# Spreading q and k to the stacked rows by TensorE, heads in pairs

## The edit

All 16 heads get resident stacks, two heads to a column block, 64 rows each (high, high, low and a zero block). A 0/1 matrix `select` made by POOL, multiplied with the packed halves, sends each row to its stacked places; ACT and DVE copy the results from PSUM. Steps go through two heads at a time, and two scores, one for each head, are issued together from rows 0 to 63 and 64 to 127. The stores and loads of q and k are gone; the queue has the 16 strips and behind them the small loads. The copies that fill `k_pad` go from ACT to POOL, and the values use banks 5 and 6.

```diff
-        q_stack = sb("q_stack", [P, 2, GROUP, SEQ], F32R)
-        k_stack = sb("k_stack", [P, 2, GROUP, SEQ], F32R)
+        q_stack = sb("q_stack", [P, PAIRS, SEQ], F32R)
+        k_stack = sb("k_stack", [P, PAIRS, SEQ], F32R)
+        select = sb("select", [P, 4, P], F32R)
...
+        VALUE_BANKS = (5, 6)
+        STACK_BANKS = ((0, 1, 2, 7), (0, 1, 2, 7), (2, 7, 3, 4), (2, 7, 3, 4))
...
             sp.wait_ge(bias_stored, 16)
-            load_first_strip(slice(STRIP - SEQ, STRIP), first_strip_end)
-            store_first(1)
-            load_stack(sp, 0, 0)
-            load_stack(sp, 1, 0)
...
-            load_strip(8)
+            for h in range(HEADS):
+                load_strip(h)
             s.load_second(sp)
-            for h in range(9, 12):
-                load_strip(h)
-            for which in range(2):
-                load_stack(sp, which, 3)
-            for h in range(12, HEADS):
-                load_strip(h)
...
# ACT
+            def copy_stacks(b):
+                for j in (0, 2):
+                    act.wait_ge(stack_ps, 4 * b + j + 1)
+                    act.activation(stack_of(b)[:, j, :], ps[:, STACK_BANKS[b][j], :], ACT.Copy).then_inc(stack_act, 1)
+
+            high_half(0)
+            high_half(1)
+            copy_stacks(0)
+            high_half(2)
+            copy_stacks(1)
+            high_half(3)
+            copy_stacks(2)
             copy_values(0)
...
+            copy_stacks(3)
             copy_values(1)
...
# TensorE
+            def stack_rows(b):
+
+                m, half = b, 2 * (b // 2)
+                pe.wait_ge(lo_done, m + 1)
+                if b >= 1:
+
+                    pe.wait_ge(stack_act, 2 * b)
+                    pe.wait_ge(stack_dve, 2 * b)
+                for part in range(2):
+                    for j in range(4):
+                        mine = slice(2 * HD * j, 2 * HD * (j + 1))
+                        mm = pe.matmul(ps[:, STACK_BANKS[b][j], :], select[mine, 2 * (b % 2) + part, :], qk_half[mine, m, part, :],
+                                       start=(part == 0), stop=(part == 1))
+                        if part == 1:
+                            mm.then_inc(stack_ps, 1)
+
+            def scores(u):
+
+                p, t, a = u // PAIR_UNITS, (u % PAIR_UNITS) // 2, u % 2
+                rows_of = slice(64 * a, 64 * a + 64)
+                pe.matmul(ps[:, SCORE_BANKS[u % len(SCORE_BANKS)], :], q_stack[rows_of, p, t * P:(t + 1) * P],
+                          k_stack[rows_of, p, :], start=True, stop=True).then_inc(scored, 1)
+
             def at_step(step):
...
+                if 2 <= step < UNITS and step % 2 == 0:
+                    if step == 2:
+
+                        pe.wait_ge(stack_act, 8)
+                        pe.wait_ge(stack_dve, 8)
+                    if step + 1 >= len(SCORE_BANKS):
+                        pe.wait_ge(s.maxed, step + 2 - len(SCORE_BANKS))
+                    scores(step)
+                    scores(step + 1)
...
-            for m in range(4):
-                qk_products(m)
-
+            qk_products(0)
+            qk_products(1)
             pe.wait_ge(bias_line, 1)
-            for t in range(TT - 1):
-                v_products(t)
-            for step in range(END):
+            pe.wait_ge(select_done, 4)
+            stack_rows(0)
+            qk_products(2)
+            stack_rows(1)
+            qk_products(3)
+
+            pe.wait_ge(stack_act, 4)
+            pe.wait_ge(stack_dve, 4)
+            scores(0)
+            scores(1)
+            stack_rows(2)
+            v_products(0)
+            v_products(1)
+            stack_rows(3)
+            v_products(2)
+            v_products(3)
+            for step in range(2, END):
                 at_step(step)
...
# DVE: bias and maximum of a unit
-                    h, t = step // TT, step % TT
+                    h, t = 2 * (step // PAIR_UNITS) + step % 2, (step % PAIR_UNITS) // 2
...
+            low_half(0)
+            low_half(1)
+            copy_stacks(0)
+            low_half(2)
+            copy_stacks(1)
+            low_half(3)
+            copy_stacks(2)
+            at_step(0)
+            at_step(1)
+            copy_stacks(3)
+            for step in range(2, END):
                 at_step(step)
```

More of the change, by code:

```diff
@@ L36 @@
 UNITS = HEADS * TT
+PAIRS = HEADS // 2
+PAIR_UNITS = 2 * TT
 VW = 32
@@ L63, in build_layer @@
     bias_dram = nc.dram_tensor("scratch_bias", (HEADS, 2 * SEQ), F32, kind="Internal")
-    qk_dram = nc.dram_tensor("scratch_qk", (2, 2, GROUPS, GROUP * HD, SEQ), F32, kind="Internal").ap()
     with ExitStack() as whole:
@@ L67, in build_layer @@
                         wg, bg, b1, b2)
-        attention = attention_part(nc, whole, shared, x, w_qkv_t, w_proj_t, b_proj, rel_table, onehot, bias_dram,
-                                   qk_dram)
+        attention = attention_part(nc, whole, shared, x, w_qkv_t, w_proj_t, b_proj, rel_table, onehot, bias_dram)
         mixing = mixing_part(nc, whole, shared, w_exp, out)
@@ L97, in _, with attention_part @@
             mixing[4](dve)
-def attention_part(nc, sems, s, x, w_qkv_t, w_proj_t, b_proj, rel_table, onehot, bias_dram, qk_dram):
+def attention_part(nc, sems, s, x, w_qkv_t, w_proj_t, b_proj, rel_table, onehot, bias_dram):
     ps, ident, x2 = s.ps, s.ident, s.x2
@@ L114, in attention_part @@
         strip = sb("strip", [P, STRIPS, STRIP])
-        q_stack = sb("q_stack", [P, 2, GROUP, SEQ], F32R)
-        k_stack = sb("k_stack", [P, 2, GROUP, SEQ], F32R)
+        q_stack = sb("q_stack", [P, PAIRS, SEQ], F32R)
+        k_stack = sb("k_stack", [P, PAIRS, SEQ], F32R)
+        select = sb("select", [P, 4, P], F32R)
+        rows_of_head = sb("rows_of_head", [P, 2, HD])
         qk_half = sb("qk_half", [P, 4, 2, SEQ], F32R)
@@ L148, in attention_part @@
         bias_stored = signal("bias_stored")
-        first_strip_end = signal("first_strip_end")
         strip_loaded = [signal(f"strip_loaded{i}") for i in range(STRIPS)]
-        stack_zero = signal("stack_zero")
+        picks_done = signal("picks_done")
+        select_zero, select_done = signal("select_zero"), signal("select_done")
         x_loaded = [signal(f"x_loaded{t}") for t in range(TT)]
@@ L162, in attention_part @@
         lo_done = signal("lo_done")
-        hi_stored = [signal(f"{name}_hi_stored") for name in "qk"]
-        qk_stored = [[signal(f"{name}_stored{g}") for g in range(GROUPS)] for name in "qk"]
+        stack_ps, stack_act, stack_dve = signal("stack_ps"), signal("stack_act"), signal("stack_dve")
         v_ps = signal("v_ps")
         v_done = signal("v_done")
-        stacks_loaded = [signal(f"stacks_loaded{i}") for i in range(2)]
         scored = signal("scored")
@@ L191, in attention_part @@
         QK_BANKS = (3, 4, 5, 6)
-        VALUE_BANKS = (QK_BANKS[0], OUT_BANK)
+        VALUE_BANKS = (5, 6)
+        STACK_BANKS = ((0, 1, 2, 7), (0, 1, 2, 7), (2, 7, 3, 4), (2, 7, 3, 4))
+        Q_HIGH, Q_LOW, K_HIGH, K_LOW = range(4)
+        HIGH_BLOCKS, LOW_BLOCKS = (slice(0, 2), slice(1, 3)), (slice(2, 3), slice(0, 1))
         WARM_UP = 10
@@ L198, in projected, with stack_of @@
             return tiles_reversed(bank) if m % 2 == 0 else bank.rearrange("p (t q) -> p t q", t=TT)
[L200 to L218, removed]
+        def stack_of(b):
+            return (q_stack, k_stack)[b % 2][:, 4 * (b // 2):4 * (b // 2) + 4, :]
         def sync(sp):
@@ L232, in load_strip @@
                 if h >= STRIPS:
-                    sp.wait_ge(s.maxed, TT * (h - STRIPS + 1))
+                    sp.wait_ge(s.maxed, PAIR_UNITS * ((h - STRIPS) // 2 + 1))
                 sp.dma_start(strip[:, h % STRIPS, :], bass.AP(tensor=bias_dram, offset=h * 2 * SEQ,
                                                              ap=[[1, P], [1, STRIP]])).then_inc(strip_loaded[h % STRIPS], 16)
[L237 to L255, removed]
@@ L257, in sync @@
-            store_first(0)
-            sp.wait_ge(bias_stored, 16)
-            load_first_strip(slice(STRIP - SEQ, STRIP), first_strip_end)
-            store_first(1)
-            load_stack(sp, 0, 0)
-            load_stack(sp, 1, 0)
-            load_first_strip(slice(0, STRIP - SEQ), strip_loaded[0])
-            load_strip(1)
-            for which in range(2):
[L267 to L279, removed]
-            load_strip(8)
-            s.load_second(sp)
-            for h in range(9, 12):
-                load_strip(h)
-            for which in range(2):
-                load_stack(sp, which, 3)
-            for h in range(12, HEADS):
-                load_strip(h)
+            sp.wait_ge(bias_stored, 16)
@@ L300, in gpsimd @@
             pool.memset(values[:, :, :, HD:HD + 1], 1.0).then_inc(setup_pool, 1)
-            pool.wait_ge(ln_out, TT)
-            for slot in range(2):
-                for stack in (q_stack, k_stack):
-                    pool.memset(stack[:, slot].bitcast(F32), 0.0).then_inc(stack_zero, 1)
```

(77 more changed lines are left out.)

## The computation

```python
qkv = (x @ w_qkv.T).reshape(B, N, 3, H, D)      # B, N, H, D = 4, 512, 16, 16
q, k, v = (jnp.transpose(qkv, (2, 0, 3, 1, 4))[i] for i in range(3))
scores = jnp.einsum('bhqd,bhkd->bhqk', q, k) * D ** -0.5
scores = scores + compute_bias(N, N, rel_bias_table)
attn = jax.nn.softmax(scores, axis=-1)
out = jnp.einsum('bhqk,bhkd->bhqd', attn, v)
```

## Baseline

| what | value |
| --- | --- |
| time, median of 3 (lowest to highest) | 269.41 us (269.36 to 272.06) |
| the profiled execution: its time, and span of its slowest core (7) | 268.01 us, 266.3 us |
| spans of the 8 cores | 252.2 to 266.3 us |
| busy: PE, DVE, ACT, POOL | 241.0, 171.5, 153.6, 73.3 us |
| chain that ended last, of the span: PE, DMA, DVE, issue | 67%, 15%, 6%, 5% |
| on that chain: k_stack from scratch_qk, scratch_qk from qk_half | 7%, 5% |
| DVE L591 (bias and maximum): busy, idle before it | 42.0 us, 38.1 us |
| PE from 62 to 103 us: busy, granted clock | 34.60 of 41 us, 0.92 |

### Its profile

One profiled execution on the slowest core, in us unless ns is written; L12 is line 12 of the kernel. 1 busy time (PEld: TensorE's weight loads), 2 busy tenths in 40 slices (PEclk: granted clock), 3 DMA queues, 4 the chain that ended last, 5 costly groups with the idle time before them and its releaser, 6 DMA issues.

```text
span 266.3 us, 4675 instructions; the slowest of 8 cores (252.2 to 266.3 us)
## 1 busy us (share of the span) xinstructions
PE 241.0 (90%) x1670; PEld 198.4 (75%) x1670; DVE 171.5 (64%) x437; ACT 153.6 (58%) x310; POOL 73.3 (28%) x121
## 2 busy tenths in 40 slices
PE   6793697998099999999999899999999999999995
PEld 6342586476047658777679775899999999999995
DVE  3331396375037845695689875588878888788742
ACT  1434055456015646172554433597999999999852
POOL 4694386565056845000333240000000000000000
PEclk9898599999959999995999999999999999999999
DMA  6858999999997002998500000004352826000001
GB/s 122 247 84 157 224 196 272 167 181 202 259 194 255 2 2 101 308 318 308 229 2 1 0 2 0 0 2 148 169 201 118 315 44 276 1 2 1 0 2 39
DMA packets 12631, 34.30 MB, mean 129 GB/s; under 512 B 4616, under 2 KB 6160, under 8 KB 11584
## 3 DMA queue, kind: packets, MB, share of 16 engines
q1 hardware_dynamic: 12576, 33.94, 46.8%
q10 hardware_dynamic: 32, 0.07, 0.1%
HBM read 31.58 MB, written 2.42 MB: 128 GB/s over the span
## 4 chain that ended last, share of the span: by engine, by line
PE 67%; DMA 15%; DVE 6%; issue 5%; SPq 4%; ACT 2%; DVEq 0%; POOL 0%
PE ps L1274 17%; PE ps L1289 17%; DMA k_stack<-scratch_qk 7%; PE ps L455 7%; DMA scratch_qk<-qk_half 5%; PE ps L444 4%; PE ps L1109 3%; PE ps L467 3%; DMA w_qkv<-in_w_qkv_t 3%; PE ps L1136 2%; SPq L214 1%; PE ps L1254 1%; PE ps L495 1%; PE ps L1211 1%; PE ps L411 1%
## 5 line engine op out<-in xcount | busy, mean ns | idle before, releaser
L591 DVE CUSTOM_DVE_ANT_0 biased<-ps,strip 128x512 f32<-128x512 f32 x64 | 42.0, 690 | 38.1 <-PE ps L444 24.4
L1274 PE MATMUL ps<-x_half,w_half 128*128 128x256 f32 x384 | 56.0, 282 | 0.5 <-ACT x_half L1042 0.5
L347 ACT ACTIVATE probs<-ps 128x1024 f32<-128x1024 f32 x32 | 32.7, 1025 | 38.2 <-PE ps L455 38.2
L314 POOL TENSOR_SCALAR biased<-biased,row_max 128x512 f32<-128x512 f32 x64 | 43.4, 693 | 36.8 <-DVE row_max L591 36.7
L1274 PEld LDWEIGHTS ps<-x_half,w_half 128*128 128x128 f32 x384 | 49.8, 188 | 0.7 <-ACT x_half L1042 0.7
L1289 PE MATMUL ps<-w_half,h_hi 128*128 128x256 f32 x256 | 48.4, 281 | 0.0
L444 PE MATMUL ps<-k_stack,q_stack 128*128 128x512 f32 x64 | 32.5, 517 | 16.1 <-DMA k_stack<-scratch_qk 9.1
L1395 DVE TENSOR_TENSOR w_half<-w_raw,w_half 128x512 fp32r<-128x512 f32 x64 | 43.6, 689 | 0.9
L1289 PEld LDWEIGHTS ps<-w_half,h_hi 128*128 128x128 f32 x256 | 39.2, 188 | 0.6 <-issue 0.3
L1540 DVE TENSOR_TENSOR h_lo<-ctxT,h_hi 128x256 fp32r<-128x256 f32 x64 | 27.2, 424 | 19.3 <-ACT h_hi L1055 18.4
L455 PE MATMUL ps<-flip,biased 128*128 128x128 f32 x256 | 39.4, 280 | 0.0
(11 more groups left out here) (203 smaller groups left out, 280.0 us busy)
## 6 DMA issues: line engine op xcount, KB each, us to landing
w_raw<-in_w_exp SPq DMA_DIRECT2D x8, 2048.0 KB, 8.2
strip<-scratch_bias SPq DMA_DIRECT2D x15, 448.0 KB, 10.1
scratch_qk<-qk_half SPq DMA_DIRECT2D x16, 128.0 KB, 7.3
q_stack<-scratch_qk SPq DMA_DIRECT2D x12, 128.0 KB, 8.3
k_stack<-scratch_qk SPq DMA_DIRECT2D x12, 128.0 KB, 8.9
w_qkv<-in_w_qkv_t SPq DMA_DIRECT2D x1, 768.0 KB, 7.4
w_ffn<-in_w_ffn SPq DMA_DIRECT2D x1, 768.0 KB, 6.5
x_in<-in_x SPq DMA_DIRECT2D x4, 128.0 KB, 2.9
```

What stands on the lines that cost most here:

```text
L314: pool.tensor_scalar(biased[:, u % RING, :], biased[:, u % RING, :], -1.0, row_max[:, u % RING:u % RING + 1], ALU.mult, ALU.add).then_inc( ...
L347: act.activation(probs[:, h % PROB_HEADS, :, t * P:(t + 2) * P].rearrange("p k (a q) -> p a k q", a=2), ps[:, bank:bank + 2, :].rearrange( ...
L591: dve.tensor_tensor_reduce(out=biased[:, step % RING, :], in0=ps[:, SCORE_BANKS[step % len(SCORE_BANKS)], :], in1=strip[:, h % STRIPS, at: ...
L1274: mm = pe.matmul(ps[:, n % ZR, 0:OWN], w_half[:, e % 2, wh, 0, c * HID + k * P:c * HID + (k + 1) * P], x_half[:, xh, c, :], start=(i == 0 ...
```

## Expected

The prediction took attention to be bound by its queue of transfers, with 15 us of holes to close. Attention ending some 16 us earlier, less 1 us for pairing, gave 269.4 - 15.4 = 254 us, range 248 to 261 us.

## Timing with the edit

The kernel now needs 5.4% less time.

The kernel after takes 254.23 us (median; 253.97 to 255.39), the kernel before 269.4 us: a ratio of 0.946, 95% interval 0.9425 to 0.9492, 15.2 us faster. The profiled executions took 268.01 and 254.33 us, so the two traces account for 13.7 us of it.

The account below looks back on a forecast made before the run.

Parts of the forecast that it names:

- Attention is bound by its queue of transfers: Attention stage, 74.3 us: the queue of transfers bounds it, not an engine; 59 us is needed, the other 15 us are holes.
- The slow work behind the hole: TensorE in attention: cold work after the 7.06 us gap that no engine explains, counted within the 15 us of holes.
- the late k stack: Third group of attention: its k stack's reload lands 12.06 us after issue and opens the group late.
- a strip behind the small loads: Attention loop: the 7.06 us that no engine explains, read as a strip queued behind the fourteen small loads.
- The change closes them in two ways: Transfer queue: taking out the q and k round trip and putting small loads last should close the 15 us of holes.
- The price ahead of the loop: Before the loop: 32 products and 16 evictions, four rounds of 2.5 to 3 us; steady loop near 29 us.
- Units at 0.67 us in the loop: Attention loop: 0.23 us of score and 0.44 us of transposes a unit; 62 units end near 87 us.
- 1 us in all for pairing: Attention loop: issuing scores in pairs leaves only one score buffered ahead, charged 1 us in all.
- the small number of score banks: Attention loop: one score buffered ahead costs 1 us; in the slower case each pair waits 0.4 us for a free bank.
- All behind attention shifts with it: After attention: everything, loads included, moves earlier with attention's end, some 16 us earlier.
- The sum, 254 us: Whole kernel: 269.4 - 15.4 = 254 us, range 248 to 261 us; chance of faster by over 1% 0.93.
- Slower by half-clock rounds and 0.4 us of wait in every pair: Rounds at half clock 7 us later, bank waits 13 us longer, loads late: about 274 us; slower by over 1% 0.03.

## Afterwards

### Why the prediction was right, and where it missed

The main cause of the 15 us is the round trip of q and k through DRAM: its stores and reloads shared one in-order queue with the strips, and their waits made the strips late. With the round trip gone and the small loads left in their old place, all else as in the kernel after, it takes 254.8 us, all but 0.6 us of the gain. It cost time in three ways.
- In front it held back the strips: with the whole round trip put back for nobody's use into the kernel after, DVE stood 5.8 to 8.6 us for the second strip and the kernel took 264.3 us.
- Together with the small loads it made a strip late in the middle: with the stores and reloads of three groups put back the kernel takes 263.2 us with the small loads early and 254.8 us with them last. In these kernels the queue waited 2.4 to 6.2 us at a stretch for TensorE's scores before it could go on with reloads; in the kernel before it waited for stores to land, 6.5 to 9.9 us a core. So the late strip has been made again, but not by the very same wait.
- A group had to wait for its stacks: in the kernel before with nothing but the small loads moved to the end, 260.0 and 261.2 us, the slowest core still waits 2.8 and 2.2 us for the stacks of the second and third group. This third way is read from the trace and no run isolates it. How the last 6 us down to 254.2 us divide between these waits, late strips and the earlier start was not separated.

The steps of the prediction, one by one:
- *Attention is bound by its queue of transfers, some 15 us of it are holes, and they close.* Right: attention's last transposes begin at 89.7 instead of 103.2 us, no strip is waited for in the kernel after, and TensorE's clock, 0.92 on average between 62 and 103 us before, is granted in full from 31 to 93 us. The slow work behind the hole that had been named is there too: on the slowest core of before the clock was 0.51 from 72 to 76 us and 0.76 from 76 to 82 us.
- *The holes are the late k stack, and a strip behind the small loads (fifteen transfers, not fourteen).* Half right. The 12.06 us of the k stack in the chain of waits are time from issue to landing, not lost time: TensorE stood 0.9 us for that stack on the slowest core, and 0.9 to 2.5 us on the four cores that show the wait at all. On the slowest core DVE lost 2.2 us to the wait for the second group's stacks and 13.6 us to strips, four times, of which the one behind the small loads took 7.8 us. Only that one shows on all eight cores, at 4.1 to 8.1 us.
- *The change closes them in two ways, the round trip out and the small loads last.* The second was not needed: 254.8 us with the small loads early, 254.2 us with them late. It is worth some 9 us, but only while the round trip is there.
- *The price ahead of the loop: 8 products a round at up to 0.23 us, four rounds of 2.5 to 3 us, first scores near 23 us, the steady loop near 29 us.* Met at 23.4 and 29.1 us, and the rounds start 2.6 to 3.0 us apart, but by another sum, and that is luck: a round's eight products took 0.66 to 0.75 us, not 1.84, as four 32-row products run side by side, and the evictions (DVE's split and two copies took 0.69 + 1.28 us) ran beside TensorE, which went from each round to 1.9 us of projections and back with at most 0.12 us of waiting.
- *Units at 0.67 us in the loop and 1 us in all for pairing.* This is the term that was mis-sized: outside the value steps (the steps in which TensorE also multiplies probabilities by values) a unit takes 0.727 us, 50 x 0.057 = 2.9 us, and the three rounds of turning the output, 0.44 us each, had been left out; the value steps, 1.79 instead of 1.87 us, gave 1 us back. The loop ended near 89.7 us where 87 us, or 88 us with the charge, had been forecast. The cause is not the small number of score banks that the prediction named but the change between 64-row scores and 128-row transposes: scores issued one at a time, which need fewer banks ahead, made the kernel 14.3 us slower, at 1.01 us a unit.
- *All behind attention shifts with it.* Right: 162.9 us from the last transposes to the end, 163.2 us before.
- *The sum, 254 us.* Met at 254.23 us, with some luck: the traces show 13.7 us where 15.4 us had been worked out, and the profiled execution of before happened to be 1.4 us faster than the median from which the sum was subtracted.
- *Slower by half-clock rounds and 0.4 us of wait in every pair.* Neither came: the rounds ran four products at a time with the clock granted in full (1.00 from 18 to 31 us), and a pair lost 0.11 us.

### What to carry to other kernels

An in-order queue turns any wait of one transfer, for another to land or for an engine to be done, into a delay of everything behind it: a strip behind waiting reloads and small loads was issued 11 us later than without the reloads. Two things may each be free there and dear together, so before moving one, ask what stands ahead of the transfer that is waited for: here taking out the round trip made the order of the rest indifferent. When several small products replace full-height ones, put those of one height together: a score of 64 rows cost as much TensorE time as two of them (0.42 and 0.43 us), and twice as many changes of height cost 14.3 us.

### What the runs showed of the hardware

- Two 64-row products of 512 columns, on rows 0 to 63 and 64 to 127 and into two banks, take the time of one, 0.42 to 0.43 us between 128-row transposes; a 128-row score took 0.23 us between the same transposes. Eight 32-row products took 0.66 to 0.75 us. By estimate, eight one after the other at 0.23 us each would be 1.84 us, 2.5 to 2.8 times as long. The Trainium skill has the side-by-side running in TensorE: Matmul & The Clock Gate, Part 3 (Packing small matmuls), with a measured speedup of 3.07 times for four 32-row products; these runs agree in kind.
- Behind a wait of 6.9 us for a strip, after TensorE had been busy for 1.75 of 6 us, its granted clock was 0.50 (the level of 1.2 GHz) from 62 to 66 us; in the kernel without that wait, 8.4 us faster, it was 1.00 in that stretch.
- Stores and reloads of three groups with no reader, small loads last, raise what the queues move from 29.05 to 32.99 MB, and cost about nothing where they hold nothing back (254.8 us against 254.2 us).

Whether full-height scores, on stacks made by TensorE and kept on the chip, would bring the pace back to 0.67 us a unit was not tried.
